# Two picked experts as plain fp32 products, and the cell adds shared out anew

## What was changed

The second expert layer gets a function of its own, `picked_experts`, which multiplies the fp32 weights and values as they are loaded; both experts' weights have their own buffers, and the tokens come in with the sum of the first expert. The functions for split experts, `Raw` and `experts`, go. Twelve columns of the cell adds leave the first expert layer (44 become 32); GpSimd adds eleven beside the picked experts and three instead of two in the normalization ahead of the relational layer. That layer's own eight stay.

```diff
 CHUNK = 11
-SHARES = (25, 8, 25, 8, 25, 4, 44, 9, 2, 5, 2, 8)
+SHARES = (25, 8, 25, 8, 25, 4, 32, 9, 2, 5, 11, 3, 8)
...
-class Raw:
...
-def experts(k, name, pairs, tiles, rows, ring, raw, acc, b1=None, affine=None, gated=False, plus=None,
-            first_loaded=True):
...
+def picked_experts(k):
+    nc, P = k.nc, k.psum
+    PICKS, HT = 2, 4
+    with ExitStack() as st:
+        k.stack = st
+        w1 = [k.sb(f"moe1_w1_{s}", [128, KD, HT * 128]) for s in range(PICKS)]
+        w2 = [k.sb(f"moe1_w2_{s}", [128, HT, D]) for s in range(PICKS)]
+        b2 = [k.sb(f"moe1_b2_{s}", [1, D]) for s in range(PICKS)]
+        g = [k.sb(f"moe1_g{s}", [128, HT, NC]) for s in range(PICKS)]
+        first_loaded, second_loaded = ([k.sem(f"moe1_{n}{s}") for s in range(PICKS)] for n in (
+            "first_loaded", "second_loaded"))
+        up_given, gelu_done, down_given, taken = (k.sem(f"moe1_{n}") for n in (
+            "up_given", "gelu_done", "down_given", "down_taken"))
+        sums = lambda b: P[0:NP, 4 + b // 2, (b % 2) * D:(b % 2 + 1) * D]
+        with nc.Block() as block:
+            @block.sync
+            def _(sp):
+                def picked(s):
+                    return sp.value_load(k.picked[0:1, s:s + 1], min_val=0, max_val=EXPERTS - 1)
+                for s in range(PICKS):
+                    e = picked(s)
+                    sp.dma_start(w1[s][:, :, :], k.ins["L1_ffn_W1"][bass.ds(e, 1)].rearrange("o (a p) n -> p (o a) n", p=128)
+                                 ).then_inc(first_loaded[s], 16)
+                    e = picked(s)
+                    sp.dma_start(w2[s][:, :, :], k.ins["L1_ffn_W2"][bass.ds(e, 1)].rearrange("o (a p) n -> p (o a) n", p=128)
+                                 ).then_inc(second_loaded[s], 16)
+                    e = picked(s)
+                    sp.dma_start(b2[s][:, :], k.ins["L1_ffn_b2"][bass.ds(e, 1), :]).then_inc(second_loaded[s], 16)
+            @block.gpsimd
+            def _(pool):
+                add_cells(k, pool, 10)
+            @block.tensor
+            def _(pe):
+                t = nc.tensor
+                def up(s):
+                    pe.wait_ge(first_loaded[s], 16)
+                    for m in range(HT):
+                        u = s * HT + m
+                        if u >= 2:
+                            pe.wait_ge(gelu_done, u - 1)
+                        for a in range(2):
+                            for kk in range(KD):
+                                last = t.matmul(P[:, 2 * (u % 2) + a, 0:HC], w1[s][:, kk, m * 128:(m + 1) * 128],
+                                                k.xT[:, kk, a * HC:(a + 1) * HC], start=(kk == 0), stop=(kk == KD - 1))
+                        last.then_inc(up_given, 1)
+                def down(s):
+                    pe.wait_ge(second_loaded[s], 32)
+                    pe.wait_ge(gelu_done, (s + 1) * HT)
+                    for b in range(NB):
+                        if s:
+                            pe.wait_ge(taken, min(b | 1, NB - 1) + 1)
+                        t.matmul(sums(b), k.ones[0:1, 0:NP], b2[s][:, :], start=True, stop=False)
+                        for m in range(HT):
+                            last = t.matmul(sums(b), g[s][:, m, b * NP:(b + 1) * NP], w2[s][:, m, :], start=False,
+                                            stop=(m == HT - 1))
+                        last.then_inc(down_given, 1)
+                up(0)
+                up(1)
+                down(0)
+                down(1)
+            @block.scalar
+            def _(act):
+                for u in range(PICKS * HT):
+                    s, m = u // HT, u % HT
+                    act.wait_ge(up_given, u + 1)
+                    nc.scalar.activation(g[s][:, m, :].rearrange("p (a n) -> p a n", a=2), P[:, 2 * (u % 2):2 * (u % 2) + 2, 0:HC],
+                                         ACT.Gelu, bias=k.picked_b1[:, u:u + 1]).then_inc(gelu_done, 1)
+            @block.vector
+            def _(dve):
+                v = nc.vector
+                for s in range(PICKS):
+                    for b in range(NB):
+                        dve.wait_ge(down_given, s * NB + min(b | 1, NB - 1) + 1)
+                        if s:
+                            dve.wait_ge(taken, b + 1)
+                        v.scalar_tensor_tensor(k.o[:, b, :], sums(b), k.gate[:, b, s:s + 1], (k.o if s else k.xn)[:, b, :],
+                                               ALU.mult, ALU.add).then_inc(taken, 1)
+    k.stack = k.all
 def moe1(k):
     nc = k.nc
     normalize(k, "ln_moe1", k.x, k.xn, k.xT, meanwhile=lambda pool: add_cells(k, pool, 8))
     route_graph(k)
-    hidden = 4
-    def expert(sp, e):
-        return sp.value_load(k.picked[0:1, bass.ds(e, 1)], min_val=0, max_val=EXPERTS - 1)
-    with ExitStack() as st:
-        k.stack = st
-        raw = Raw(k, "moe1", hidden, 128,
-                  lambda sp, e, n: k.ins["L1_ffn_W1"][bass.ds(expert(sp, e), 1)].rearrange(
-                      "o (a p) n -> p (o a) n", p=128),
-                  lambda sp, e: k.ins["L1_ffn_W2"][bass.ds(expert(sp, e), 1)].rearrange(
-                      "o (a p) n -> p (o a) n", p=128),
-                  lambda sp, e: k.ins["L1_ffn_b2"][bass.ds(expert(sp, e), 1), :])
-        experts(k, "moe1", 1, hidden, 128, 4, raw, k.o, lambda e, m: k.picked_b1[:, bass.ds(e * hidden + m, 1)],
-                first_loaded=False)
-    def add_tokens(dve, c):
-        c(nc.vector.tensor_tensor(k.o[:, :, :], k.o[:, :, :], k.xn[:, :, :], ALU.add))
-    normalize(k, "ln_moe1_out", k.o, k.o, k.xT, pre=add_tokens)
+    picked_experts(k)
+    normalize(k, "ln_moe1_out", k.o, k.o, k.xT)
...
-                    add_cells(k, pool, 11)
+                    add_cells(k, pool, 12)
...
-    normalize(k, "ln_rgcn", k.x, k.xn, k.xT, meanwhile=lambda pool: add_cells(k, pool, 10))
+    normalize(k, "ln_rgcn", k.x, k.xn, k.xT, meanwhile=lambda pool: add_cells(k, pool, 11))
```

More of the change, by code:

```diff
@@ L1133, in experts @@
-def experts(k, name, pairs, tiles, rows, ring, raw, acc, b1=None, affine=None, gated=False, plus=None,
-            first_loaded=True):
[L1144 to L1149, removed]
-    with ExitStack() as st:
-        k.stack = st
[L1152 to L1259, removed]
-                                        last = products3(
-                                            t, P[0:rows, 2 * (n + q) + a, 0:WC // 2],
-                                            [w1[c][:, r, n, kk, :] for r in range(2)],
-                                            [xp[:, r, kk, a * WC // 2:(a + 1) * WC // 2] for r in range(2)],
-                                            kk == 0, kk == KD - 1)
-                                last.then_inc(up3_given if n else up_given[q], 1)
-                            if m == 2:
-                                pe.wait_ge(output_taken, i * 2 + s + 1)
-                                for b in range(3):
-                                    if not biased:
-                                        t.matmul(P[0:NP, 4 + b, :], k.zeros16[:, 0:NP], k.zeros16[:, :], start=True, stop=False)
-                                    else:
-                                        for r in range(2):
-                                            t.matmul(P[0:NP, 4 + b, :], one[:, :], b2[:, r, :], start=(r == 0),
-                                                     stop=False)
-                            for n in {1: (), 2: (0, 1)}.get(m, (m - 1,)):
-                                down(n % tiles, nth(i, s, n + 2, 2) + 1)
-                down(tiles - 1, pairs * tiles + 1)
-            @block.scalar
-            def _(act):
-                open_slots(act, *up_taken)
-                with act.Fori(0, pairs) as i:
-                    for s in range(2):
-                        for m in range(tiles):
-                            q = m % U
-                            act.wait_ge(up_given[q], nth(i, s, m, U) + 1)
-                            act.wait_ge(h_ready[m % 2], nth(i, s, m, 2) + 1)
-                            nc.scalar.activation(g[m % 2][:, :].rearrange("p (a n) -> p a n", a=2),
-                                                 P[0:rows, 2 * q:2 * q + 2, 0:WC // 2], ACT.Silu if gated else ACT.Gelu,
-                                                 bias=0.0 if gated else b1(i * 2 + s, m)).then_inc(up_taken[q], 1)
-            @block.vector
-            def _(dve):
-                v = nc.vector
-                cuts = KD if affine else 0
-                def done(ins, count):
-                    ins.then_inc(high_part, 1)
-                    dve.wait_ge(high_part, count)
-                def make_x(e, slot, kk, count):
-                    done(v.tensor_scalar(x[:, kk, :], k.xT[:, kk, :], col(k, affine[0], e + kk * (EXPERTS + 1)),
-                                         col(k, affine[1], e + kk * (EXPERTS + 1)), ALU.mult, ALU.add), count - 1)
-                    return cut(v, x[:, kk, :], xe[slot][:, 0, kk, 0:NC], xe[slot][:, 1, kk, 0:NC],
```

(78 more changed lines are left out.)

## The program it belongs to

```python
def _L1_ffn_ref(x, Wr, br, W1, b1, W2, b2, gamma, beta):
    ...
    logits = jnp.mean(x, axis=1) @ Wr + br
    routing_weights = jax.nn.softmax(logits, axis=-1)
    ...
    top_w, top_i = jax.lax.top_k(rw_tok, K)          # K = 2, alike for every row
    top_w = jax.nn.softmax(top_w, axis=-1)
    xf = x.reshape(N, D)
    h = jax.nn.gelu(jnp.einsum('nd,edf->enf', xf, W1) + b1[:, None, :], approximate=False)
    y = jnp.einsum('enf,efd->end', h, W2) + b2[:, None, :]
    w_dense = jnp.zeros((N, E), x.dtype).at[jnp.arange(N)[:, None], top_i].add(top_w)
    out = jnp.einsum('ne,end->nd', w_dense, y).reshape(B, S, D)
    out = _layer_norm(out + x, gamma, beta)
    return out
...
x = x + _L0_ffn_ref(_layernorm(x, axis=-1)[None], ...)[0]      # first expert layer
x = x + _L1_gnn_ref(_layernorm(x, axis=-1), L1_gnn_W_self, L1_gnn_W_neigh, L1_gnn_b, src, dst)
x = x + _L1_ffn_ref(_layernorm(x, axis=-1)[None], ...)[0]      # second expert layer
x = x + _L2_gnn_ref(_layernorm(x, axis=-1), edge_weight1, ...) # relational layer, reads the cells
```

## Where the time went without the edit

| | |
|---|---|
| time, median of 3 runs | 2057.49 us (2045.05 to 2062.55) |
| the profiled execution's own time, and its span | 2061.74 us, 2059.9 us |
| mean granted TensorE clock | 0.869 |
| TensorE busy | 1567.7 us (76%) |
| VectorE busy | 1078.1 us (52%) |
| GpSimd busy | 666.6 us (32%) |
| ScalarE busy | 534.8 us (26%) |
| cell adds | 165, 332.7 us of GpSimd, 2016 ns each |

### Profiler output for the unedited kernel

One profiled execution on the slowest core, in us unless ns is written; L12 is line 12 of the kernel. 1 busy time (PEld: TensorE's weight loads), 2 busy tenths in 40 slices (PEclk: granted clock), 3 DMA queues, 4 the chain that ended last, 5 costly groups with the idle time before them and its releaser, 6 DMA issues. The chain is left out here.

```text
span 2059.9 us, 26351 instructions
## 1 busy us (share of the span) xinstructions
PE 1567.7 (76%) x7782; PEld 1190.1 (58%) x7783; DVE 1078.1 (52%) x2928; ACT 534.8 (26%) x1112; POOL 666.6 (32%) x479
## 2 busy tenths in 40 slices
PE   5777698989709954367999979819884899997465
PEld 3654475767608943254776756618774466665454
DVE  6999887878562312552222247722112488882111
ACT  3655243333202310110000002301000166662110
POOL 2544057575535465413000000020002277770001
PEclk9999798999759986687999989959997799998687
DMA  7950541313167944114676630045772377760265
GB/s 267 335 157 0 206 126 2 84 2 84 1 238 231 345 123 77 32 36 145 215 182 217 215 105 1 1 148 177 234 211 97 92 199 200 200 191 21 97 235 172
DMA packets 166956, 293.48 MB, mean 142 GB/s; under 512 B 83114, under 2 KB 123290, under 8 KB 156626
## 3 DMA queue, kind: packets, MB, share of 16 engines
q1 hardware_dynamic: 76514, 235.20, 34.1%
q0 software_dynamic: 89920, 52.89, 12.5%
q10 hardware_dynamic: 432, 4.22, 0.5%
HBM read 240.22 MB, written 51.63 MB: 142 GB/s over the span
## 5 line engine op out<-in xcount | busy, mean ns | idle before, releaser
L792 POOL DMA_INDIRECT cells<-cell_add,cell x165 | 332.7, 2016 | 320.8 <-DMA cells<-cell_add,cell 110.9
L1839 POOL DMA_INDIRECT edge_rows<-node_tables,e_srci x168 | 167.4, 996 | 97.9 <-issue 50.6
L1959 PE MATMUL psum<-rgcn_all_h,rgcn_cells 125*125 125x256 f32 x800 | 177.2, 384 | 6.0 <-DVE rgcn_cells L1916 5.8
L1959 PEld LDWEIGHTS psum<-rgcn_all_h,rgcn_cells 125*125 125x125 f32 x800 | 152.1, 190 | 33.4 <-issue 10.5
L1405 POOL DMA_INDIRECT sorted_tokens<-xn,slot x20 | 25.0, 1251 | 425.7 <-POOLq L1024 402.6
L519 PE MATMUL psum<-const,xn 125*128 125x125 f32 x100 | 24.0, 422 | 133.4 <-DVE xn L575 129.0
L635 PE MATMUL psum<-kT,q_halves 128*125 128x313 f32 x352 | 120.0, 428 | 3.5 <-PEq L804 2.3
L2208 PE MATMUL psum<-moe_tokens,moe_first 128*114 128x128 f32 x816 | 103.2, 292 | 20.5 <-DMA moe_first<-in_moe_first 17.6
L2508 DVE TENSOR_TENSOR edge_pre<-psum,edge_rows 128x512 f32<-128x512 f32 x168 | 112.5, 683 | 9.4 <-PE psum L2413 8.6
L2208 PEld LDWEIGHTS psum<-moe_tokens,moe_first 128*114 128x114 f32 x816 | 100.9, 195 | 25.4 <-DMA moe_first<-in_moe_first 22.0
L1414 POOL DMA_INDIRECT moe_back<-sorted_results,slot x15 | 18.6, 1238 | 282.5 <-DMA sorted_results<-moe_y 278.5
(11 more groups left out here) (474 smaller groups left out, 3346.7 us busy)
## 6 DMA issues: line engine op xcount, KB each, us to landing
cells<-zeros SPq DMA_DIRECT2D x2, 12500.0 KB, 64.9
rgcn_cells<-cells SPq DMA_DIRECT2D x40, 625.0 KB, 4.1
rgcn_more_cells<-cells SPq DMA_DIRECT2D x40, 625.0 KB, 5.2
moe_first<-in_moe_first SPq DMA_DIRECT2D x17, 1369.0 KB, 16.7
moe_first<-in_moe_first SPq DMA_DIRECT2D x17, 1030.0 KB, 8.0
pairs<-key_rows SPq DMA_DIRECT2D x12, 1375.0 KB, 10.6
moe_second<-in_moe_second SPq DMA_DIRECT2D x12, 1152.0 KB, 6.7
moe_wd<-in_moe_down SPq DMA_DIRECT2D x12, 1152.0 KB, 7.8
```

Source lines behind the costliest of these rows:

```text
L792: k.nc.gpsimd.indirect_dma_start(out=k.cells[n % 2], out_offset=bass.IndirectOffsetOnAxis(ap=k.cell[:, n:n + 1], axis=0), in_=k.cell_add[: ...
L1839: k.nc.gpsimd.indirect_dma_start(out=rows[:, :], out_offset=None, in_=table, in_offset=bass.IndirectOffsetOnAxis(ap=index[:, n:n + 1], axi ...
L1959: m = t.matmul(P[0:NP, 4 + b // 2, (b % 2) * D:(b % 2 + 1) * D], near[u % 4][0:NP, r * NODES + b * NP:r * NODES + (b + 1) * NP], ah[j % 2] ...
```

## Forecast, written ahead of the run

The prediction took GpSimd's adds before the gather to bound the first expert layer's end and TensorE the second expert layer; 18.5 + 6 = 24.5 us off 2057.5 gave 2033 us, range 2018 to 2046.

## Timing with the edit

The edit saved 1.2% of the run time.

The changed kernel takes 2026.99 us (median of 4 runs, 2020.32 to 2032.55) where the kernel before took 2051.27 us on the same chips (4 runs, 2043.05 to 2062.55). The ratio is 0.9878, with a 95% interval of 0.983 to 0.9925: about 24 us, or 1.2%, faster.

What follows compares the result with a forecast made beforehand.

Steps and rivals of the forecast that it cites:

- the first place: End of the first expert layer: without twelve adds GpSimd waits only for the last store; layer ends some 18.5 us earlier.
- the second: Second expert layer, bound by TensorE: full fp32 products end near 902, last sum 902.6 instead of 908.6; 6 us earlier.
- The adds hold the gather for 18.5 us: First expert layer's end: twelve adds of 2.28 us delay GpSimd's fetch of results to 771.70; removing them saves some 18.5 us.
- the sum: The forecast's arithmetic over both expert layers: 18.5 + 6 = 24.5 us off 2057.5, so 2033 us.
- After that the last store bounds the layer, not the adds: First expert layer's end: GpSimd free at about 743.4, waits for the last store, about 753, some 3 us after issue.
- The expert layer ends 6 us earlier: Second expert layer: 40 us of fp32 products plus about 2 for slow clock, from 860; 902.6 where 908.6 stood.
- The slow clock after the idle head costs about 2 us: Start of the second expert layer's products: TensorE's lower clock after idling adds about 2 us to their 40 us.
- The counter-case: Second expert layer: lower clock throughout doubles TensorE's 40 us, time about 2073 us; slower given 0.03.
- Eleven adds fit beside the picked experts: Second expert layer: GpSimd's eleven adds take 25 us beside TensorE's roughly 40 us of products.
- One more add fits beside the next normalization: Normalization ahead of the relational layer: one more add fits, and that layer's start only moves up.

## Review

### Why the prediction was right

The forecast was 2033 us, some 24.5 us off, and 24 us came off. The main cause of the gain is that twelve cell adds no longer stand between the first expert layer's last result and GpSimd's gather of the results. That wait went from 22.7 us to 2.4 us. Moving the adds while the old split-part products were kept gave a ratio of 0.9881 (by the medians alone 0.992, 17 us), so most or all of the gain of the whole change (0.9878); the new expert layer with the adds left where they were gave 1.0022, no gain. With half of the adds moved the wait was 12.9 us.

That the gain came out within 1 us of the forecast one is partly luck. In the two traces the first place gave 1.8 us more than forecast and the second 1.4 us less, 1.55 and 1.2 us were lost elsewhere, and the interval of the ratio allows for 15 to 35 us. And the forecast of 2033 us started from a median of 2057.5 us for the kernel before, which beside the changed kernel was 2051.3; hence 2027 and not 2033.

Point by point:

- *The adds hold the gather for 18.5 us.* Right in mechanism and nearly in size: 20.3 us. The row to read was the idle column ahead of the gather: 0.30 us of issue, so GpSimd came straight from another add and had not waited for any data, while VectorE had written its last result 22.7 us earlier. The store landed sooner than estimated: the gather started 2.4 us behind the last result tile, 2.0 us after the store's issue, where the sum had 4 us behind the tile.
- *After that the last store bounds the layer, not the adds.* Right. GpSimd stood idle for 3.6 us until the store had landed, and with six further adds taken away the gather still came 2.42 us behind the last result tile.
- *The expert layer ends 6 us earlier.* The sum set 42 us of full fp32 products from weights ready at 860 against the split products. The direction was right in the trace, the size too large: 4.6 us with the adds moved, 3.8 us with the new layer alone, and no gain in time that could be measured alone. The products took 44.2 us. The mis-sized term is the bias. Each product counted as two passes (two matmul instructions), and the sum gave the bias's two 226 ns each like all others, 2.26 us for a block of 125 tokens with eight wide passes; a block took 2.54 us. With the bias products left out it took about 1.73 us, so the bias costs about 0.8 us of each block, some 8 us of the layer's ten blocks against 4.5 in the sum. The wide passes were a little faster than assumed, some 217 ns where eighty ran in one piece; the 226 came from a piece of sixteen.
- *The slow clock after the idle head costs about 2 us.* About right: the granted clock was 0.56 in the stretch of the first products and 1.00 (2.4 GHz) behind it. The 32 products with the first weights took 18.7 us; at the 0.53 us of the full clock they are 16.9, which leaves 1.8 for the slow start. The counter-case, in which the lower clock held through the stretch and made the kernel slower, did not come.
- *Eleven adds fit beside the picked experts.* Right: the last began at 859.58, and TensorE worked until 881.4. But this room was not made by the plain products. GpSimd's splitting left enough between the weight tiles: put there, the eleven adds made the old layer 1.0 us longer (60.4 instead of 59.4).
- *One more add fits beside the next normalization.* Wrong by 1.2 us: the add itself ended at 907.20, 0.6 us ahead of ScalarE, but the next layer began 1.5 us after ScalarE's end instead of 0.3. Seven traces agree: with two adds there the next layer's first load comes 5.9 us after the variances, with three 7.0 to 7.1.

Two small terms were not foreseen. On the way to the second expert layer 1.55 us of the lead were lost, 0.9 of it at the end of the graph layer between. There GpSimd's nine adds met a wait of 6.4 us for a cell transfer (5.0 before) and ended last (805.50, VectorE 805.27), where before GpSimd had been done 0.7 us ahead of VectorE (827.18 and 827.88). And where the adds stayed, the wait for the gather was 22.7 us in the trace of the kernel before and 27.3 in that of the new expert layer alone. From the first expert layer's third add to the gather GpSimd needed 152.2 and 156.8 us, with 52 and 61 us of waits for the transfers of earlier adds in them; why these vary was not tried.

### What to carry to other kernels

Side work on an engine is free only until that engine has to do something on the chain: look at what stands directly ahead of its first chain instruction, and count how much side work lies between the data's readiness and it. Move just that much; here, moving more gained nothing. Before an arithmetic scheme is rewritten to make room for side work, test the room that is there by putting the side work between the engine's own tiles.

### What the runs showed of the hardware

- A thin fp32 bias product (one row of weights, two matmul instructions of 256 columns) between wide ones cost about 0.8 us, about twice two wide instructions (some 217 ns each): a block took 2.54 us with it and 1.73 without. Why was not tried.
- An indirect add of 125 values cost GpSimd 2.28 us in quiet stretches, but about 4 us each over the first expert layer's tiles, where it waited on the transfers of adds before it (30 adds from 616.4 to 744.8 in the trace after, 4.3 us each).
- An add that ends 0.6 us before the other engines are done still held the barrier between two blocks by 1.2 us (three adds there in four traces, two in three).
